# A transformer layer on eight cores: token units moved from the norm stage into the attention, part of the normalization moved to ScalarE

## The edit

The first two token units leave the norm stage and become units 44 and 45 of the attention stage, which so has 70 units instead of 68; GpSimd normalizes their tiles there. ScalarE normalizes the second tile of each of the first four pairs as x * rstd + shift; GpSimd computes that shift and no longer negates the mean for its own tiles. The jobs and VectorE's list are reordered, the filler matmuls ahead of W0 and T2 go, queries' norms fall into 11 groups instead of 12, and the eviction of Wvo goes from ScalarE to VectorE, right before the row sums' eviction.

```diff
-ORD = [0, 2, 1, 3, 4, ...
+ORD = [0, 1, 2, 3, 4, ...
-JOBS = """T0 T1 K0 T2 T3 K1 W0 Q00 Q01 T4 T5 K2 Q02 W1 Q10 Q11 Q12 T6 T7 K3 Q03 Q13 W2 Q20 Q21 Q22 T8 Q23 W3 T9
+JOBS = """T0 T1 K0 T2 T3 W0 K1 Q00 T4 Q01 T5 K2 W1 Q02 Q10 T6 Q11 Q12 T7 W2 K3 Q20 Q03 Q13 W3 Q21 T8 Q22 Q23 T9
           Q30 T10 K4 Q31 T11 Q32 T12 K5 Q33 T13 T14 K6 K7 T15 K8""".split()
+SPLIT = 4
-UNITS = [("x", t, 0, D) for t in ORD[:2]]
-KA = len(UNITS)
-UNITS += [("g", i, 0, D) for i in range(22)] + [("u", i, 0, D) for i in range(22)]
+UNITS = [("g", i, 0, D) for i in range(22)] + [("u", i, 0, D) for i in range(22)]
 K_GU = len(UNITS)
-K_D = K_GU
+UNITS += [("x", t, 0, D) for t in ORD[:2]]
+K_D = len(UNITS)
 UNITS += [("d", i, c0, cl) for i in range(8) for c0, cl in HGR]
...
 def att_units(it):
-    n = KF - KA
-    return range(KA + n * it // 16, KA + n * (it + 1) // 16)
+    return range(KF * it // 16, KF * (it + 1) // 16)
...
+    def applied(t):
+        p = t // 2
+        if t % 2 == 0:
+            return s_even, p + 1
+        return (s_odd, p + 1) if p < SPLIT else (s_late, p + 1 - SPLIT)
...
+            def shifts(p):
+                c = slice(2 * p, 2 * p + 2)
                 e.tensor_scalar(out=nmr[:, c], in0=mv[:, c, 0], scalar1=-1.0, scalar2=1.0, op0=ALU.mult,
                                 op1=ALU.mult).then_inc(s_nm, 1)
-                e.wait_ge(s_sd, n + 1)
-                e.tensor_tensor(out=rstd[:, c], in0=sd[:, c], in1=powr[:, 0:cl], op=ALU.pow).then_inc(s_rs, 1)
-                e.wait_ge(s_nm, n + 1)
-                e.wait_ge(s_rs, n + 1)
+                e.wait_ge(s_nm, p + 1)
+                e.tensor_tensor(out=shift[:, c], in0=nmr[:, c], in1=rstd[:, c], op=ALU.mult).then_inc(s_sh, 1)
...
             for p in range(15):
                 inverse_deviation(p, 2 * p, 2)
+                if p < SPLIT:
+                    shifts(p)
                 apply(2 * p)
-                apply(2 * p + 1)
-                if p < KA:
-                    if p == 1:
-                        e.wait_ge(s_wcast, 1)
-                    normal(p, xr[LOAD_OF[("x", p)] % 7][:, 0, :])
+                if p >= SPLIT:
+                    apply(2 * p + 1)
...
+                    if UNITS[k + 1][0] == "x":
+                        e.wait_ge(d_win[(k + 1) % 3], 16 * (loads_before(k + 1) + 1))
+                        normal(k + 1, win[(k + 1) % 3][:, :])
                     square(k)
...
-            IDLE = {"T0": 64, "T1": 16, "K0": 16, "W0": 32, "T2": 16}
+            IDLE = {"T0": 64, "T1": 16, "K0": 16}
...
+            def apply_odd(p):
+                t = 2 * p + 1
+                if t >= 4:
+                    e.wait_ge(s_tr, t - 3)
+                e.wait_ge(s_sh, p + 1)
+                e.activation(out=xnb[t % 4][:, :], in_=xr[LOAD_OF[("x", p)] % 7][:, 1, :], func=AF.Identity,
+                             bias=shift[:, t:t + 1], scale=rstd[:, t:t + 1]).then_inc(s_odd, 1)
+            apply_odd(0)
+            apply_odd(1)
             for job in JOBS:
+                if job == "K0":
+                    apply_odd(2)
+                if job == "T3":
+                    apply_odd(3)
...
-                if c == 1 and it - 1 in VO_AT:
-                    j = VO_AT[it - 1]
-                    e.wait_ge(s_vo, j + 1)
-                    e.activation(out=Wvo[:, j, :].rearrange("p (c n) -> p c n", c=2),
-                                 in_=ps[:, 6 - 2 * (j % 2):8 - 2 * (j % 2), :], func=AF.Identity).then_inc(s_voev, 1)
...
-            query_norms(2)
-            token_unit(0)
-            cast(3)
+            cast(3)
+            query_norms(2)
+            pair(8)
             query_norms(3)
-            pair(8)
-            key_norms(3)
             pair(9)
...
+            def wvo_evict(j):
+                v.wait_ge(s_vo, j + 1)
+                v.tensor_copy(out=Wvo[:, j, :].rearrange("p (c n) -> p c n", c=2),
+                              in_=ps[:, 6 - 2 * (j % 2):8 - 2 * (j % 2), :]).then_inc(s_voev, 1)
             for it in range(16):
                 for step, k in enumerate(att_units(it)):
...
                     to_grid_down(k - 1, up)
+                    if step == 0 and it - 1 in VO_AT:
+                        wvo_evict(VO_AT[it - 1])
                     if it >= 1 and step == 0:
                         sums_evict(it - 1)
```

More of the change, by code:

```diff
@@ L30 @@
 HGR = [(0, 1024), (1024, 1024), (2048, 768)]
-ORD = [0, 2, 1, 3, 4, 5, 6, 7, 8, 9, 10, 11, 12, 13, 14, 15]
+ORD = [0, 1, 2, 3, 4, 5, 6, 7, 8, 9, 10, 11, 12, 13, 14, 15]
 VO_AT = {4: 0, 5: 1, 6: 2, 7: 3}
@@ L45 @@
 KLAST = [0, 1, 2, 3, 4, 5, 6, 8]
-QGROUPS = [["Q00"], ["Q01"], ["Q02", "Q10"], ["Q11"], ["Q12", "Q03"], ["Q13", "Q20"], ["Q21"], ["Q22"],
+QGROUPS = [["Q00"], ["Q01"], ["Q02", "Q10"], ["Q11"], ["Q12", "Q20"], ["Q03", "Q13", "Q21"], ["Q22"],
            ["Q23", "Q30"], ["Q31"], ["Q32"], ["Q33"]]
 QGROUP_OF = {q: g for g, qs in enumerate(QGROUPS) for q in qs}
-UNITS = [("x", t, 0, D) for t in ORD[:2]]
-KA = len(UNITS)
-UNITS += [("g", i, 0, D) for i in range(22)] + [("u", i, 0, D) for i in range(22)]
+UNITS = [("g", i, 0, D) for i in range(22)] + [("u", i, 0, D) for i in range(22)]
 K_GU = len(UNITS)
-K_D = K_GU
+UNITS += [("x", t, 0, D) for t in ORD[:2]]
+K_D = len(UNITS)
 UNITS += [("d", i, c0, cl) for i in range(8) for c0, cl in HGR]
@@ L87, in att_units @@
 def att_units(it):
-    n = KF - KA
-    return range(KA + n * it // 16, KA + n * (it + 1) // 16)
+    return range(KF * it // 16, KF * (it + 1) // 16)
 def loads_before(k):
-    return sum(1 for m in range(k % 3, k, 3) if m >= KA and UNITS[m][0] != "h")
+    return sum(1 for m in range(k % 3, k, 3) if UNITS[m][0] != "h")
 def tokens_upto(k):
@@ L181, in build_program @@
     km = at("km", [128, 8], F32, R4 + 27200)
-    qm = at("qm", [128, 12], F32, R4 + 27424)
+    qm = at("qm", [128, 11], F32, R4 + 27424)
     kmx = at("kmx", [128, 1], F32, R4 + 27264)
@@ L200, in build_program @@
     nmr = at("nmr", [128, 32], F32, R5 + 192)
+    shift = at("shift", [128, 8], F32, R4 + 27456 + 32)
     bm2 = at("bm2", [128, 64, 2], F32, R5 + 320)
@@ L223, in build_program @@
     d_st = sems("d_st", 2)
-    s_prep, s_con, s_mv, s_sd, s_nm, s_rs, s_apply, s_tr, s_trev = [
-        sem(n) for n in ("prep", "con", "mv", "sd", "nm", "rs", "apply", "tr", "trev")]
+    s_prep, s_con, s_mv, s_sd, s_nm, s_rs, s_sh, s_tr, s_trev = [
+        sem(n) for n in ("prep", "con", "mv", "sd", "nm", "rs", "sh", "tr", "trev")]
+    s_even, s_odd, s_late = sem("even"), sem("odd"), sem("late")
     s_main, s_mainev, s_wab, s_wabev, s_sq, s_nrm = [
@@ L269, in load_part @@
                     else:
-                        e.wait_ge(s_apply, 2 * b + 2)
-                        if b < KA:
-                            e.wait_ge(s_xn, b + 1)
+                        for t in (2 * b, 2 * b + 1):
+                            e.wait_ge(*applied(t))
                 if kind == "w":
@@ L324, in _ @@
                     lat_transpose(1)
-                    put(0)
             e.wait_ge(s_wcast, 2)
[L327 to L330, removed]
+            for k in range(3):
+                load(k)
             for c in range(2, 8):
                 lat_transpose(c)
-            for k in range(KA, KF):
-                if k == KA:
+            for k in range(KF):
+                if k == 0:
                     e.wait_ge(s_main, N_MAIN)
@@ L391, in inverse_deviation @@
                 c = slice(c0, c0 + cl)
-                e.wait_ge(s_mv, n + 1)
+                e.wait_ge(s_mv, c0 + cl)
                 e.tensor_scalar(out=sd[:, c], in0=mv[:, c, 1], scalar1=1e-5, scalar2=1.0, op0=ALU.add,
                                 op1=ALU.mult).then_inc(s_sd, 1)
+                e.wait_ge(s_sd, n + 1)
+                e.tensor_tensor(out=rstd[:, c], in0=sd[:, c], in1=powr[:, 0:cl], op=ALU.pow).then_inc(s_rs, 1)
+                e.wait_ge(s_rs, n + 1)
+            def shifts(p):
+                c = slice(2 * p, 2 * p + 2)
                 e.tensor_scalar(out=nmr[:, c], in0=mv[:, c, 0], scalar1=-1.0, scalar2=1.0, op0=ALU.mult,
                                 op1=ALU.mult).then_inc(s_nm, 1)
-                e.wait_ge(s_sd, n + 1)
-                e.tensor_tensor(out=rstd[:, c], in0=sd[:, c], in1=powr[:, 0:cl], op=ALU.pow).then_inc(s_rs, 1)
-                e.wait_ge(s_nm, n + 1)
-                e.wait_ge(s_rs, n + 1)
+                e.wait_ge(s_nm, p + 1)
+                e.tensor_tensor(out=shift[:, c], in0=nmr[:, c], in1=rstd[:, c], op=ALU.mult).then_inc(s_sh, 1)
             def apply(t):
@@ L405, in apply @@
                 e.tensor_scalar(out=xnb[t % 4][:, :], in0=xr[LOAD_OF[("x", t // 2)] % 7][:, t % 2, :],
-                                scalar1=nmr[:, t:t + 1], scalar2=rstd[:, t:t + 1], op0=ALU.add,
-                                op1=ALU.mult).then_inc(s_apply, 1)
+                                scalar1=mv[:, t, 0:1], scalar2=rstd[:, t:t + 1], op0=ALU.subtract,
+                                op1=ALU.mult).then_inc(applied(t)[0], 1)
```

(63 more changed lines are left out.)

## What the kernel has to compute

```python
xn  = layernorm(x)                       # x: 4 x 4096 x 1024, no gain or offset
q   = xn @ Wq.T                          # 8 heads of 256
lat = xn @ Wkv_down.T                    # rank 64
k, v = lat @ Wk_up.T, lat @ Wv_up.T
att = softmax(q @ k.T / 16) @ v
out = x + att @ Wo.T + ffn(xn)

def fp4(x):                              # blocks of 16 along the last dimension
    scale = max(abs(block)) / 6
    return nearest(block / scale, [0, .5, 1, 1.5, 2, 3, 4, 6]) * scale
def ffn(x):                              # inner width 2816
    h = silu(fp4(x) @ fp4(w_gate).T) * (fp4(x) @ fp4(w_up).T)
    return fp4(h) @ fp4(w_down).T
```

## Where the time went without the edit

| | us |
|---|---|
| median of 3 runs | 1150.96 (1147.87 to 1153.1) |
| profiled execution, its own time | 1148.91 |
| span of its slowest core | 1147.3 |
| TensorE / VectorE / ScalarE / GpSimd busy | 1066.4 / 950.5 / 698.4 / 408.0 |
| first exponential (end of the norm stage) | at 123.65 |
| exponentials, 512, total busy | 516.6 |
| first token unit on VectorE | 62.43 to 71.26 |
| 32 filler matmuls ahead of job W0, on the chain | 2.06 |
| statistics of pair 8 done on VectorE | at 76.97 |
| VectorE's waits for TensorE ahead of the row sums' eviction | 36.5, 10 times of 16 |

### Profiler output for the unedited kernel

How to read it: one execution, slowest core, us unless ns; L and a number is a source line. 1 busy time by engine, 2 the same in 40 slices (tenths; PEclk the granted TensorE clock), 3 DMA queues, 4 the chain that set the end, 5 groups by cost and what they waited for, 6 DMA issues and landing times.

```text
span 1147.3 us, 19611 instructions; the slowest of 8 cores (1142.1 to 1147.3 us)
## 1 busy us (share of the span) xinstructions
PE 1066.4 (93%) x6227; PEld 425.5 (37%) x6227; DVE 950.5 (83%) x1158; ACT 698.4 (61%) x768; POOL 408.0 (36%) x377
## 2 busy tenths in 40 slices
PE   6788799998999999999999989999999999999998
PEld 5445222222222222222222344444444444444443
DVE  4789868799988988898878787889888888888874
ACT  3458799999999999999999622222222222222220
POOL 6638323333333333333332232333332333223322
PEclk8899799999999999999999998999999999999999
DMA  9991946744443545454443333333333433334333
GB/s 277 339 300 47 179 85 141 140 110 121 115 114 88 124 113 120 105 116 107 113 97 87 73 90 63 99 91 96 82 93 99 96 97 83 94 81 100 90 71 99
DMA packets 163364, 132.90 MB, mean 116 GB/s; under 512 B 140800, under 2 KB 140928, under 8 KB 160320
## 3 DMA queue, kind: packets, MB, share of 16 engines
q1 hardware_dynamic: 153840, 106.28, 37.7%
q0 software_dynamic: 9424, 25.37, 9.1%
HBM read 89.80 MB, written 12.71 MB: 89 GB/s over the span
## 4 chain that ended last, share of the span: by engine, by line
PE 81%; issue 6%; DVE 4%; DMA 3%; POOL 2%; ACT 2%; SPq 0%; DVEq 0%; ACTq 0%; POOLq 0%
PE ps L643 20%; PE ps L615 14%; PE ps L672 13%; PE ps L675 13%; PE ps L694 12%; PE ps L557 4%; PE ps L687 2%; DMA win<-Wg 2%; DVE bm L836 1%; POOL xnb L405 1%; DVE win L850 1%; ACT xnT L739 1%; PE ps L529 1%; DMA xr<-x_tok 1%; PE ps L710 1%
## 5 line engine op out<-in xcount | busy, mean ns | idle before, releaser
L792 ACT ACTIVATE P<-ps,negB 128x1024 bf16<-128x1024 f32 x512 | 516.6, 1287 | 8.0 <-PE ps L615 4.1
L643 PE MATMUL ps<-P,latN 128*64 128x512 bf16 x2048 | 320.1, 392 | 6.0 <-ACT Wvo L797 5.6
L615 PE MATMUL ps<-qT,latT 64*128 64x512 bf16 x1024 | 201.9, 383 | 30.4 <-ACT P L792 1.7
L764 ACT ACTIVATE Mb<-win 128x1024 bf16<-128x1024 f32 (+1 forms) x62 | 62.1, 1002 | 212.3 <-DVE win L850 212.2
L458 POOL TENSOR_TENSOR Mb<-win 128x1024 bf16<-128x1024 f32 (+1 forms) x68 | 125.3, 1843 | 151.9 <-DVE win L850 151.4
L672 PE MATMUL ps<-WgT,xqT 128*128 128x512 bf16 (+1 forms) x768 | 168.6, 363 | 6.1 <-DVE win L1065 6.0
L836 DVE TENSOR_REDUCE bm<-win 128x64 f32<-128x1024 f32 (+1 forms) x132 | 154.1, 1167 | 18.1 <-DMA win<-Wg 8.3
L675 PE MATMUL ps<-WuT,xqT 128*128 128x512 bf16 (+1 forms) x768 | 168.6, 363 | 0.0
L861 DVE SCALAR_TENSOR_TENSOR win<-Mb,win 128x1024 f32<-128x1024 bf16 (+1 forms) x132 | 156.7, 1187 | 13.9 <-POOL Mb L458 10.2
L869 DVE SCALAR_TENSOR_TENSOR Mb<-Mb,win 128x1024 bf16<-128x1024 bf16 (+1 forms) x132 | 159.7, 1210 | 7.5 <-DVE win L861 0.9
L615 PEld LDWEIGHTS ps<-qT,latT 64*128 64x128 bf16 x1024 | 62.8, 92 | 260.5 <-issue 260.5
(11 more groups left out here) (86 smaller groups left out, 662.0 us busy)
## 6 DMA issues: line engine op xcount, KB each, us to landing
xr<-x_tok SPq DMA_DIRECT2D x15, 1024.0 KB, 14.0
win<-Wg SPq DMA_DIRECT2D x22, 512.0 KB, 4.9
win<-Wu SPq DMA_DIRECT2D x22, 512.0 KB, 3.8
xr<-Wq SPq DMA_DIRECT2D x8, 1024.0 KB, 15.8
win<-Wd SPq DMA_DIRECT2D x16, 512.0 KB, 4.0
xo<-x_tok POOLq DMA_DIRECT2D x16, 512.0 KB, 4.4
o_out<-xo POOLq DMA_DIRECT2D x15, 512.0 KB, 3.8
win<-x_tok SPq DMA_DIRECT2D x14, 512.0 KB, 3.9
```

The source lines that it names most:

```text
L615: mm = e.matmul(ps[:, 2 * (ev % 2) + a, :], latT2[r, c * 128:(c + 1) * 128], qT[r, j, qc * 512:(qc + 1) * 512], start=True, stop=True)
L643: mm = e.matmul(ps[64 * a:64 * a + 64, b + n, :], latN[:, w0:w0 + 64], P[(32 * it + c) % 4][:, a * 512:(a + 1) * 512], start=(c == 0), sto ...
L792: e.activation(out=P[g % 4][:, :].rearrange("p (c n) -> p c n", c=2), in_=src, func=AF.Exp, bias=negB[:, j:j + 1], scale=SCALE).then_inc(s ...
```

## A guess before measuring

TensorE was taken as the norm stage's main worker, with gaps, and ScalarE as the attention's bound. Norm stage 8 us off, attention 5 us on, FFN unchanged: about 3 us off, 1147 us, 1138 to 1157 in 8 of 10 cases.

## Timing with the edit

The kernel now needs 3.5% more time.

The changed kernel is slower: 1.0351 times the kernel before, 95% interval 1.0292 to 1.0409. The medians, 1209.09 us against 1152.03 us, contain executions in which some cores were disturbed; the ratio leaves those out. The profiled execution took 1191.82 us, its slowest core 1190.3 us.

The account below looks back on a forecast made before the run.

Parts of the forecast that it names:

- The step that failed: Norm stage: halving GpSimd's share of the first four pairs loosens its hold on the last transposes; part of 8 us off.
- The rest of the norm stage: Norm stage: earlier statistics, transposes interleaved with projections and dropped filler matmuls recover half of TensorE's 13.1 us gaps; about 8 us off.
- The attention: Attention: four Wvo evictions leaving ScalarE take 4 us off, VectorE's late evictions put about 9 us on; 5 us net longer.
- The way to a slower kernel that was named: Norm stage gives back only 3 us, VectorE's lag costs attention 12 us more than it saves: 1160 us; slower's chance 0.20.

## Review

### Why the prediction was wrong

**The step that failed: the price of one apply was taken to be unchanged.** The prediction said that the change halves GpSimd's share of the first four pairs and so loosens its hold on the norm stage, 8 us off. But the change also turned apply from "add the negated mean" into "subtract the mean", and subtracting made one apply (the normalization of one tile) on GpSimd 3.78 us long instead of 1.20 us. One slow apply is longer than two quick ones, so even in the first four pairs GpSimd had more to do. That operator is the main cause of the measured outcome: with adding put back alone in the changed kernel, the norm stage ended at 114.7 us instead of 156.0 us and the kernel took 0.9979 times the time of before instead of 1.0351; with subtracting put alone into the kernel before, it took 1.0534 times as long. The sum had no term for it: it left the length of an apply as it was in the kernel before, and the instruction that the changed kernel has in its place was not looked at.

**The rest of the norm stage came out right in size, but not by the working given.** The prediction gave 8 us: half of the 13.1 us of gaps that TensorE has in three stretches, for earlier statistics, less work on GpSimd and the interleaved order, and the time of the dropped filler matmuls. With apply adding again the first exponential came 8.9 us earlier than before the change, at 114.7 us against 123.6 us. But TensorE's gaps gave little of it. These are the stretches up to the first exponential, of the kernel before and of the changed kernel with apply adding (the first engine is TensorE; the number behind the five engines is its granted clock):

```profile
0.00:123.65 123.65, 92.65 (x759) 56.01 (x759) 89.85 (x154) 64.19 (x94) 72.27 (x99) 0.89 0.75 235
```

```profile
0.00:114.70 114.70, 85.81 (x711) 51.74 (x711) 71.71 (x137) 68.53 (x97) 60.46 (x97) 0.94 0.82 249
```

TensorE's idle time fell from 31.0 to 28.9 us, by 2.1 us and not by more than 6; its busy time fell by 6.8 us. Its 48 filler matmuls are gone, an estimated 3.1 us of that at the 2.06 us that 32 of them took before; behind the rest may stand the granted clock, 0.94 on the mean and not 0.89. On the mean of the eight cores the stage became 7.7 us shorter, 3.5 us by gaps and 4.2 us by busy time. So that the sum came out at 8 us was in part luck. Which part of the change closed which gap was not run.

**The attention was right in its mechanism and too small in size.** Forecast: four evictions of about 1 us off ScalarE, some 9 us of new waits because VectorE comes to three of the four late, 5 us net. Measured on the slowest core: 10.5 us longer in the changed kernel, 11.9 us with apply adding again; moving the evictions back to ScalarE took 9.3 us of that away. (On the mean of the eight cores: 8.3, 9.0 and 10.1 us.) VectorE was late for the first, second and fourth eviction and had 4.44 us to spare before the third, as forecast. What was mis-sized is the wait: ScalarE's exponentials waited 16.7 us for TensorE where they had waited 4.1 us, 12.6 us more and not 9. TensorE's longest wait was 4.8 us, not 3, and behind it the matmuls ran at half the clock for some microseconds:

```profile
360.00:362.00 2.00, 0.61 (x4) 0.21 (x4) 2.00 (x4) 0.00 (x0) 0.00 (x0) 0.62 1.02 164
362.00:364.00 2.00, 2.00 (x11) 0.37 (x8) 2.00 (x2) 0.91 (x1) 1.60 (x3) 0.50 0.60 231
364.00:366.00 2.00, 2.00 (x9) 0.32 (x10) 1.51 (x4) 1.32 (x2) 1.86 (x2) 0.50 0.02 5
366.00:368.00 2.00, 2.00 (x13) 0.43 (x12) 2.00 (x3) 1.50 (x2) 0.00 (x0) 0.68 0.05 2
```

These are stretches of 2 us of the changed kernel around its second eviction of Wvo (360.02 us); the first engine is TensorE, the fourth ScalarE, then GpSimd, and the number behind them is the granted clock. TensorE had hardly worked, 0.61 us of two; then it was full at a clock of 0.50, the lower of its levels (1.2 GHz), and ScalarE, which is otherwise full, got 0.91, 1.32 and 1.50 us of work out of two.

**The way to a slower kernel that was named was another one.** It was a norm stage that gives back only 3 us and an attention that loses 12 us, 1160 us in all. The second half came nearly true, with 10.5 us; the norm stage did not fall short, it was turned round by a cost that stood in no row of the kernel before.

### What to carry to other kernels

A rewrite that saves an instruction by changing an operator is a new instruction, and its price on that engine has to be read from a row with that operator, not from the old one; here no row of the profile before had a subtract on GpSimd over a full tile, and that should have widened the range. An engine with wide gaps in a stage hides a slower instruction only until the gaps are full: 28 applies that are 2.58 us longer put 72 us of work on GpSimd, and the stage became 41 us longer. Work moved off a full engine is worth moving only to one that arrives in time: 4 us taken from ScalarE cost 13 us of waits, because the engine that took it over was still at its queued work for three of the four.

### What the runs showed of the hardware

On GpSimd, TENSOR_SCALAR over 128 x 1024 from f32 to bf16, with two scalars per partition, took 1.20 us as add and multiply and 3.78 us as subtract and multiply; with add, both operands (a plain column, and every second column of an interleaved tile) took the same. The Trainium skill, GPSIMD Engine Reference, section 4.1 Engine selection, calls elementwise work with one input "roughly line-rate" on GpSimd. By that, the trace agrees for add if VectorE's cast of a tile of that size out of PSUM is the measure, 1.20 us against 1.22 us, and not if its cast between two tiles in the on-chip memory SBUF is, 1.29 us (median) for twice the elements; for subtract, which took three times as long, it agrees with neither.

From 180 to 240 us, six of the eight cores of the changed kernel ran the attention at a granted clock of 0.81, which is neither of the two levels, and two, cores 2 and 3, at 1.00. Cores 1 and 2 in this stretch:

```profile
180.00:240.00 60.00, 60.00 (x356) 14.38 (x354) 38.71 (x45) 60.00 (x60) 17.08 (x18) 0.81 0.51 93
180.00:240.00 60.00, 56.41 (x360) 15.82 (x359) 45.00 (x52) 60.00 (x61) 21.24 (x22) 1.00 0.57 113
```

It cost little there, and ScalarE's busy time, 60.00 us on all eight, does not show it: TensorE was busy 60.00 us at 0.81 and 56.41 us at 1.00, and an exponential began every 1.020 us on core 1 and every 1.002 us on core 2, which makes about 1.1 us in the 60 us, an estimate from these two spacings.
